# Sparse search: a second PSUM bank for threshold scores, and a new order of flags, virtual tile and sums

### What does this kernel compute?

```python
Q, K, V = heads(x @ Wq + bq), heads(x @ Wk + bk), heads(x @ Wv + bv)
scores = jnp.einsum('bhqd,bhkd->bhqk', Q, K) / np.sqrt(d)
k_keep = int(s * (1.0 - SPARSITY))             # 51 of s = 512
vals, idx = jax.lax.top_k(scores, k_keep)
...
sparse = jnp.zeros((n, s), scores.dtype).at[rows, idx.reshape(n, k_keep)].set(vals.reshape(n, k_keep)).reshape(b, H, s, s)
attn = jax.nn.softmax(sparse, axis=-1)
out = jnp.einsum('bhqk,bhkd->bhqd', attn, V)
```

### What does the change do?

- `g_p` has two banks, used in turn. The threshold scores of a tile wait for the mask of the tile two before, not of the one before.
- `db` has one bank instead of two. Its users take it in the order flag, virtual tile's mask, virtual tile's scores, F1 (sums of the dropped), F0 (sums of the kept), T (statistics). The virtual tile's mask is turned by transposes to bf16, which fit one bank, instead of matmuls to float32 in two.
- The flag matmuls stand behind the first threshold and exponential scores of the round, and VectorE reads them between the first two of its 8-largest operations.
- The virtual tile's scores are made at slot 13, between threshold and exponential scores, instead of slot 12, behind both. VectorE copies them at the end of the threshold chain instead of in its middle.
- F1 is turned at slot 13, F0 at 14, T at 15 (before: both F at 13, T at 14). VectorE's `finish` is split in two with a mask between: `dropped` reads F1, `finish` reads F0.

```diff
-MASK_AT, SCORE_AT, TALLY_AT = 10, 12, 14
+MASK_AT, SCORE_AT, TALLY_AT = 10, 13, 14
...
-        db = pb("db", [P, 2, S])
+        db = pb("db", [P, S])
         h_p = pb("h_p", [P, S])
-        g_p = pb("g_p", [P, S])
+        g_p = pb("g_p", [P, 2, S])
...
-        order = ["flag", "F0", "F1", "T"]
+        order = ["flag", "F1", "F0", "T"]
...
         def to(pe, g, u):
-            before, k = half(g, u)
-            wait(pe, s_df[k], before)
-            return db[:, k, :]
+            wait(pe, s_df, use(g, u))
+            return db[:, :]
...
         def released(eng, g, u):
-            before, k = half(g, u)
-            wait(eng, s_df[k], before + 1)
+            wait(eng, s_df, use(g, u) + 1)
...
-                        if finals(g) and s == 0:
-                            o = to(pe, g, "flag")
-                            wait(pe, s_cfin, g - 1)
-                            pe.matmul(o[0:1, 0:TILES], one[:, :], fail[:, r % 2, :], start=True, stop=False)
-                            pe.matmul(o[0:1, 0:TILES], one[:, :], low[:, r % 2, :], start=False, stop=True).then_inc(s_du, 1)
                         back, k = unit(s)
                         if keys(g, back):
...
-                            wait(pe, s_mk, TILES * (g - back) + k)
-                            pe.matmul(g_p[:, :], stack_k[rows_of(i, STAT), q, SIDE_MASK, i // 2, at],
+                            wait(pe, s_mk, TILES * (g - back) + k - 1)
+                            pe.matmul(g_p[:, k % 2, :], stack_k[rows_of(i, STAT), q, SIDE_MASK, i // 2, at],
                                       stack_q[rows_of(i, STAT), q, i // 2, :], start=True, stop=True).then_inc(s_gp, 1)
+                        if s == SCORE_AT and counts(g):
+                            wait(pe, s_qf, g)
+                            for pair in range(2):
+                                mm = pe.matmul(db[:, :], q_sel[0:HALF, pair, 0, :], score_k[0:HALF, (r - 1) % 2, pair, :],
+                                               start=(pair == 0), stop=(pair == 1))
+                            mm.then_inc(s_vu, 1)
                         back, k = late(s)
                         if keys(g, back):
...
                             pe.matmul(h_p[:, :], stack_k[rows_of(i, STAT), q, SIDE_EXP, i // 2, at],
                                       stack_q[rows_of(i, STAT), q, i // 2, :], start=False, stop=True).then_inc(s_hp, 1)
+                        if finals(g) and s == 0:
+                            o = to(pe, g, "flag")
+                            wait(pe, s_cfin, g - 1)
+                            pe.matmul(o[0:1, 0:TILES], one[:, :], fail[:, r % 2, :], start=True, stop=False)
+                            pe.matmul(o[0:1, 0:TILES], one[:, :], low[:, r % 2, :], start=False, stop=True).then_inc(s_du, 1)
                         if s == MASK_AT and counts(g):
...
+                            o = db[:, :].bitcast(BF16)
                             for pair in range(2):
                                 for t in range(TB):
-                                    mm = pe.matmul(db[0:HALF, pair, t * P:(t + 1) * P],
-                                                   sel_b[:, pair, t, :, :].rearrange("p h c -> p (h c)")[:, 0:HALF], m.ident_b[:, :],
-                                                   start=True, stop=True)
+                                    mm = pe.transpose(o[0:HALF, (TB * pair + t) * P:(TB * pair + t + 1) * P],
+                                                      sel_b[:, pair, t, :, :].rearrange("p h c -> p (h c)")[:, 0:HALF], m.ident_b[:, :])
                             mm.then_inc(s_mu, 1)
-                        if s == SCORE_AT and counts(g):
-                            wait(pe, s_qf, g)
-                            for pair in range(2):
-                                mm = pe.matmul(db[:, 0, :], q_sel[0:HALF, pair, 0, :], score_k[0:HALF, (r - 1) % 2, pair, :],
-                                               start=(pair == 0), stop=(pair == 1))
-                            mm.then_inc(s_vu, 1)
                         if s == 13 and counts(g):
                             wait(pe, s_vcp, g)
-                        if s == 13 and ends(g):
-                            for k in range(2):
-                                o = to(pe, g, f"F{k}")
-                                wait(pe, s_u, 2 * (g - 3))
-                                for t in range(TB):
-                                    mm = pe.transpose(o[:, t * P:(t + 1) * P], u_sb[:, k, t * P:(t + 1) * P], m.ident[:, :])
-                                mm.then_inc(s_du, 1)
-                        if s == 14 and finals(g):
+                        if s in (13, 14) and ends(g):
+                            k = 14 - s
+                            o = to(pe, g, f"F{k}")
+                            wait(pe, s_u, 2 * (g - 3))
+                            for t in range(TB):
+                                mm = pe.transpose(o[:, t * P:(t + 1) * P], u_sb[:, k, t * P:(t + 1) * P], m.ident[:, :])
+                            mm.then_inc(s_du, 1)
+                        if s == 15 and finals(g):
                             o = to(pe, g, "T").bitcast(BF16)
...
-                    dve.tensor_scalar(drop[:, ch % 2, i, :], g_p[:, :], 0.0, None, ALU.is_lt).then_inc(s_mk, 1)
+                    dve.tensor_scalar(drop[:, ch % 2, i, :], g_p[:, k % 2, :], 0.0, None, ALU.is_lt).then_inc(s_mk, 1)
...
-                        o = used(dve, g, "flag")
-                        dve.tensor_copy(flags[:, 1:], o[0:1, 0:TILES]).then_inc(s_flag, 1)
-                        dve.tensor_reduce(flags[:, 0:1], o[0:1, 0:TILES], AX.X, ALU.max).then_inc(freed(g, "flag"), 1)
-                        released(dve, g, "flag")
...
                         dve.max(ext[:, q, TILES, 1:9], score_v[:, :]).then_inc(s_fin, 1)
-                        for j in range(AHEAD):
+                        eight(g, q, 0)
+                        o = used(dve, g, "flag")
+                        dve.tensor_copy(flags[:, 1:], o[0:1, 0:TILES]).then_inc(s_flag, 1)
+                        dve.tensor_reduce(flags[:, 0:1], o[0:1, 0:TILES], AX.X, ALU.max).then_inc(s_df, 1)
+                        eight(g, q, 1)
+                        released(dve, g, "flag")
+                        wait(dve, s_flag, g - 1)
+                        carry()
+                        for j in range(2, AHEAD):
                             eight(g, q, j)
...
                         did(dve.tensor_reduce(thr[:, :], pick[:, 2, :, :], AX.X, ALU.add))
-                        keep_extra(g)
                         wait_own()
...
                         dve.tensor_tensor(pt[2], sr, pt[1], ALU.subtract).then_inc(s_sp, 1)
+                        keep_extra(g)
                     masks(g, 13)
                     if ends(g):
+                        dropped(g, r)
+                    masks(g, 14)
+                    if ends(g):
                         finish(g, r, batch)
-                    masks(g, 14)
                     masks(g, 15)
...
+                def dropped(g, r):
+
+
+                    mT = columns(used(dve, g, "F1"))
+                    dve.tensor_copy(tot[:, :, :, :], mT[:, :, :, 0:VW]).then_inc(s_f, 1)
...
+                    dve.tensor_tensor(tot[:, :, :, :], mT[:, :, :, 2 * VW:3 * VW], tot2[:, :, :, :], ALU.add).then_inc(s_df, 1)
                     released(dve, g, "F1")
...
+                    dve.tensor_tensor(tot2[:, :, :, :], tot[:, :, :, :], fl, ALU.mult).then_inc(s_f, 1)
...
+                def finish(g, r, batch):
+
+
+                    q = (r - 4) % QUADS
+                    uT = columns(used(dve, g, "F0"))
...
+                    dve.tensor_tensor(tot[:, :, :, :], uT[:, :, :, 0:VW], tot2[:, :, :, :], ALU.add).then_inc(s_df, 1)
```

More of the change, by code:

```diff
@@ L1007, in search_attention @@
         cb = pb("cb", [P, 2, S])
-        db = pb("db", [P, 2, S])
+        db = pb("db", [P, S])
         h_p = pb("h_p", [P, S])
-        g_p = pb("g_p", [P, S])
+        g_p = pb("g_p", [P, 2, S])
         u_p = [pb(f"u_p{i}", [P, S]) for i in range(2)]
-        (s_load, s_init, s_ld0, s_ld1, s_vld0, s_vld1, s_kl0, s_kl1, s_st0, s_st1, s_cu, s_cf0, s_cf1, s_cnt, s_big, s_nt, s_po, s_cfin, s_du, s_df0, s_df1, s_flag, s_fin, s_top,
+        (s_load, s_init, s_ld0, s_ld1, s_vld0, s_vld1, s_kl0, s_kl1, s_st0, s_st1, s_cu, s_cf0, s_cf1, s_cnt, s_big, s_nt, s_po, s_cfin, s_du, s_df, s_flag, s_fin, s_top,
          s_sel, s_sp, s_fl, s_hp, s_gp, s_exp, s_mk, s_pv, s_u, s_f, s_tok, s_pass, s_pass2, s_pass3, s_split2, s_wk, s_zero, s_sb, s_mu, s_qm, s_qf, s_vu, s_vcp, s_nv, s_vc, s_vk) = map(sem, (
-             "load", "init", "ld0", "ld1", "vld0", "vld1", "kl0", "kl1", "st0", "st1", "cu", "cf0", "cf1", "cnt", "big", "nt", "po", "cfin", "du", "df0", "df1", "flag", "fin", "top",
+             "load", "init", "ld0", "ld1", "vld0", "vld1", "kl0", "kl1", "st0", "st1", "cu", "cf0", "cf1", "cnt", "big", "nt", "po", "cfin", "du", "df", "flag", "fin", "top",
```

(49 more changed lines are left out.)

### What does the profiler show before the change?

One profiled execution on the slowest core, in us unless ns is written; L12 is line 12 of the kernel. 1 busy time (PEld: TensorE's weight loads), 2 busy tenths in 40 slices (PEclk: granted clock), 3 DMA queues, 4 the chain that ended last, 5 costly groups with the idle time before them and its releaser, 6 DMA issues. The chain is left out here.

```text
span 3430.4 us, 65810 instructions
## 1 busy us (share of the span) xinstructions
PE 2677.5 (78%) x16015; PEld 1051.4 (31%) x16015; DVE 2309.0 (67%) x4828; ACT 2148.7 (63%) x4878; POOL 1172.9 (34%) x2719
## 2 busy tenths in 40 slices
PE   5989887997635867877777888787777765888877
PEld 4555555775401111111111111121111241222234
DVE  3666553333746878778787787787886446888745
ACT  2555533332488867888878888887884244777710
POOL 0000000000057756666666766766766000000000
PEclk8999998998955555556656555655766677999978
DMA  2000000000910000100100000100000033111000
GB/s 61 2 2 2 2 2 25 1 0 7 295 25 24 26 22 19 30 21 25 30 21 25 28 22 25 29 21 26 21 25 20 2 125 92 40 39 39 25 7 25
DMA packets 130917, 109.40 MB, mean 32 GB/s; under 512 B 14952, under 2 KB 129928, under 8 KB 130512
## 3 DMA queue, kind: packets, MB, share of 16 engines
q1 hardware_dynamic: 130512, 105.37, 10.4%
HBM read 61.67 MB, written 42.47 MB: 30 GB/s over the span
## 5 line engine op out<-in xcount | busy, mean ns | idle before, releaser
L1425 ACT ACTIVATE se_junk<-se_score,se_nt 128x512 bf16<-128x512 f32 x1024 | 725.1, 711 | 83.6 <-POOL se_nt L1186 53.9
L1170 POOL TENSOR_TENSOR se_work<-se_side,se_score 128x512 f32<-128x512 bf16 x512 | 586.4, 1164 | 169.9 <-DVE se_ext L1483 160.1
L1561 DVE TENSOR_SCALAR se_drop<-se_g_p 128x512 bf16<-128x512 f32 x512 | 352.0, 687 | 205.5 <-PE se_g_p L1366 192.4
L1445 ACT ACTIVATE se_w<-se_h_p 128x512 f32<-128x512 f32 x512 | 301.1, 588 | 290.2 <-PE se_h_p L1376 289.7
L1476 DVE TENSOR_SCALAR_CACHE_REDUCE se_score<-se_cb 128x512 f32<-128x512 f32 x512 | 347.0, 680 | 132.0 <-PE se_cb L1344 118.9
L1366 PE MATMUL se_g_p<-se_stack_q,se_stack_k 54*128 54x512 bf16 x512 | 282.3, 551 | 185.4 <-DVE se_drop L1561 179.1
L1429 ACT ACTIVATE se_side<-se_score,se_level 128x512 bf16<-128x512 f32 x512 | 362.3, 713 | 3.6 <-POOL se_level L1192 3.0
L1882 DVE TENSOR_REDUCE dn_stat<-dn_s_p 128x2 f32<-128x1024 f32 x256 | 306.1, 1220 | 61.9 <-PE dn_s_p L1820 58.5
L1483 DVE MAX8 se_ext<-se_work 128x8 f32<-128x512 f32 x512 | 344.4, 684 | 0.0
L1862 ACT ACTIVATE dn_e<-dn_h_p 128x512 f32<-128x512 f32 x512 | 276.9, 595 | 81.0 <-PE dn_h_p L1807 79.1
L1375 PE MATMUL se_h_p<-se_drop,se_neg_i 128*128 128x512 bf16 x512 | 283.6, 554 | 56.0 <-ACT se_w L1445 54.0
(11 more groups left out here) (347 smaller groups left out, 4742.6 us busy)
## 6 DMA issues: line engine op xcount, KB each, us to landing
se_stack_k<-parts SPq DMA_DIRECT2D x128, 96.0 KB, 2.6
parts<-ps_part SPq DMA_DIRECT2D x24, 384.0 KB, 3.3
parts<-ps_part SPq DMA_DIRECT2D x24, 256.0 KB, 2.6
se_score_q<-parts SPq DMA_DIRECT2D x64, 96.0 KB, 2.3
se_score_k<-parts SPq DMA_DIRECT2D x64, 96.0 KB, 2.4
se_stack_q<-parts SPq DMA_DIRECT2D x64, 96.0 KB, 2.3
parts<-pd_part SPq DMA_DIRECT2D x16, 384.0 KB, 3.2
dn_stack_q<-parts SPq DMA_DIRECT2D x64, 96.0 KB, 2.3
```

Of the source, the lines that this page charges most:

```text
L1170: pool.tensor_tensor(work[:, j % 8, :], side[:, j, :], score[:, (r - back) % 2, j, :], ALU.mult).then_inc(s_wk, 1)
L1425: act.activation(junk[:, n % 2, :], score[:, p, col, :], ACT.Sign, bias=nt[:, p, col:col + 1], accum_out=cs[:, p, rnd, col:col + 1]).then_ ...
L1445: act.activation(w[:, ch % 2, i, :], h_p[:, :], ACT.Exp).then_inc(s_exp, 1)
L1561: dve.tensor_scalar(drop[:, ch % 2, i, :], g_p[:, :], 0.0, None, ALU.is_lt).then_inc(s_mk, 1)
```

### How long did it take before?

| | |
|---|---|
| time, median of 3 runs | 3437.98 us (3434.65 to 3440.35) |
| the profiled execution's own time | 3432.16 us |
| its span in the trace | 3430.4 us |
| busy in the span: TensorE, VectorE, ScalarE, GpSimd | 78%, 67%, 63%, 34% |
| score copies, L1476 | 512, 680 ns each |
| masks, L1561 | 512, 687 ns each |
| exponentials, L1445 | 512, 588 ns each |
| tallies, L1425 and L1429 | 1024 and 512, 711 and 713 ns each |

### What was expected?

The prediction took round trips between engines, none of them full, to set each search group's period. It counted (2.5 - 0.3) x 32 = 70 us off 3438, giving 3368 us, range 3310 to 3425.

### Did it help?

Faster: a run takes 0.64% less time than it did.

The changed kernel takes 3414.81 us (median of four, 3409.85 to 3418.67), the kernel before beside it 3439.16 us: ratio 0.9936, 95% interval 0.9916 to 0.9955. That is 24 us instead of 70. The profiled execution took 3416.75 us, its span 3415.0 us.

The account below looks back on a forecast made before the run.

Parts of the forecast that it names:

- half of VectorE's 5.2 us a round of waiting for threshold scores: At the threshold bank: second bank and later flag matmuls cut VectorE's wait for threshold scores by 2.5 us a group.
- 0.3 us for the single `db` bank: At the chain's end: both sums and statistics pass one db bank behind the 0.69 us copy, costing 0.3 us a group.
- The step that failed: In each of 32 search groups: 2.5 us less VectorE wait, less 0.3 us given back, shortens the program by 70 us.
- The strongest way to the other side: Chain's end: TensorE waits on single db bank, delaying exponentials; 3 us a group lost against 2.5, 3454 us; slower 0.08.

### Why was the prediction right in direction and wrong in size?

**The forecast.** The prediction said that the rounds are set by engines waiting for one another, that the second threshold bank and the flags' later place would take half of VectorE's 5.2 us a round of waiting for threshold scores off the round, less 0.3 us for the single `db` bank, and that this makes 70 us. The program became 24 us faster (3414.8 beside 3439.2 us, ratio 0.9936): inside the range of 3310 to 3425 us, near its end, and a third of the change that was forecast.

**The step that failed** is the one from a wait removed to time won. The prediction let 2.5 us a round of VectorE's wait come through as 2.5 us off the round, and put 0.3 us on what comes back. The wait did go, just as counted: VectorE waited 3.14 us a round ahead of its masks instead of 5.64 (means over 26 rounds, as all that follow). But VectorE works its list in order, and 3.2 us turned up further down that list. It waits 1.16 us a round more ahead of the virtual tile's 8-largest, where GpSimd's product is now late (1.64 us, 0.48 before), 1.11 more ahead of the score copies, nearly all of it at the branch on the flags (idle ahead of the first copy 2.88 us, 1.90 before), and 0.90 more for the sums and statistics, which pass the one `db` bank behind the copy that moved to the chain's end (1.14, 0.24 before): three times the 0.3 us that the prediction put on it. The copy does this without the single bank, too: with it moved and `db` in two banks VectorE waited 1.1 us a round for the sums. In all VectorE's waits grew, from 9.85 to 10.27 us a round, and the round became 0.54 us shorter (51.26 to 50.72) instead of 2.2.

**The main cause of the measured gain**, in the trace of the changed kernel, is what the prediction counted at nothing: VectorE's busy time, which fell by 1.1 us a round (40.89 to 39.79) while its waits grew by 0.4. The virtual tile's mask product takes 0.68 us from bf16 instead of 1.21 from float32, 0.5 us a round. And with the copy of the virtual tile's scores behind the threshold chain, 44 of the 128 small operations that split the statistics into bf16 parts run under one of GpSimd's masked products instead of 67; each one that does takes 1.1 us instead of 0.2, so this is 23 x 0.87 / 32 = 0.6 us a round. That the direction came out right was luck in part: it did not come from the waits, on which the forecast stood.

**The bank was not what cut VectorE's wait.** With the bank in place but the old wait for the mask of the tile before, VectorE waited 54.1 us for threshold scores instead of 54.4 (in 1200 us, 23 rounds; 120.4 in the kernel before) and the kernel kept nearly all of its gain (ratio 0.9951). With the flag matmuls ahead of the first threshold scores again VectorE's wait was back at 108.6 us. So it was the flags' place that cut it. The bank moved TensorE's wait from the threshold scores to the exponential scores, 181.8 us of waiting with it and 174.9 without. Nor is it that the bank stood at the wrong score: given to the exponential scores it made the same time (ratio 0.9940), with TensorE's wait back at the masks. What the bank is worth in the whole stays open. By the times it is 0.15% with the flags' new place and 0.13% with the old one, both within the intervals; in the single traces the search is 6 and 15 us shorter with it.

**The flags' place took back what it gave.** It won 0.89 us a round ahead of the virtual tile's 8-largest and lost 1.12 between these and the first score copy (5.50 us, 4.38 before). From the load of the flags' value 3.7 us pass until the first operation behind the branch, in every order that was run; 8-largest operations that run in that time cost nothing, and the change moved about half of them out of it (0.82 us left there of 1.78). With the flags read first again, and TensorE's new order kept, the kernel took 3402.4 us beside 3440.8 (ratio 0.9877), the fastest of all, though the one execution that was traced, at 3413.9 us, shows no shorter round. With the flags back on both engines it was no slower than the changed kernel (ratio 0.9915).

**Which edits the gain needs.** By the times it needs neither bank nor flags' place: with bank wait and flags as before, the virtual tile's bf16 mask, its later scores and copy and the sums one after the other gave a ratio of 0.9928, and 0.9955 with the banks of the kernel before, where the whole change gave 0.9936. And they win only together: bf16 alone gave 0.9996 (74 small operations were caught, 67 before), bf16 with the later scores and copy 1.0007, later scores, copy and new sums with float32 1.0001. In these three VectorE's busy time fell by 0.1, 1.2 and 0.6 us a round and its waits grew by 0.0, 1.2 and 0.6; with all three edits together it was 0.8 against 0.5. This describes why a pair comes out at nothing, and does not explain it; the new sums alone, and the later scores and copy alone, were not run. The traces do not bear the times out here: in the traced executions the search was only 3.4 us shorter with the three edits, and 4.0 us longer with them in the old banks, but 15.5 us shorter with the whole change. By what part of a round the three edits alone win is therefore not shown.

**The strongest way to the other side**, TensorE waiting at the chain's end for the copy, did happen: 48.5 us in 23 rounds, 2.1 us each. ScalarE's wait for scores did not grow with it (148.3 us, then 145.1), so exponentials were not held up as feared; what it cost was the 0.90 us a round of VectorE's wait for sums and statistics.

### What carries over to other kernels?

A wait in a table of waits is not time to be won: in a round where every engine works a list in order, ask what the freed engine meets next on its list, and count only what is left after that. Busy time that goes from such a list comes through only where the next wait does not grow by as much: here 1.1 us less of it a round gave 0.5 us in the changed kernel, and nothing with the bf16 mask and the later scores and copy alone, where the waits grew by 1.2. Around a branch on data, put work that waits for nothing just ahead of the load of the value, so that it runs beneath the branch. And before a small gain is given to one edit, see whether the trace shows it where the edit acts, and not only the time of the whole program.

### What did the runs show of the hardware?

- From the load of a value that VectorE branches on to the first operation behind the branch 3.70 us passed on average, in the trace before and in that of the change (26 rounds each, 3.54 to 3.96 us), while operations already issued ran on beneath it: 1.85 us of idle time with 1.78 us of 8-largest in it, 2.83 with 0.82. The branch that ends the loop held VectorE's next mask up by 2.65 to 2.84 us in six rounds of the changed kernel.
- A VectorE operation of 128x32, SBUF to SBUF, took 0.2 us alone and 1.1 us on average when begun under a GpSimd product of 128x512, in two traces without exception (67 and 44 operations under, 61 and 84 not). The 128x512 operations that read PSUM, and the 8-largest, kept their 0.68 us.
- The product of 112x1024 took 1.21 us with one operand float32 in PSUM and 0.68 us with it bf16 in PSUM.
